# Attention of a sandwich layer: projections issued between key tiles, two heads in the row halves of the array

**Profiler page.** How to read it: one execution, slowest core, us unless ns; L and a number is a source line. 1 busy time by engine, 2 the same in 40 slices (tenths; PEclk the granted TensorE clock), 3 DMA queues, 4 the chain that set the end, 5 groups by cost and what they waited for, 6 DMA issues and landing times. The chain is left out here.

```text
span 2416.7 us, 35587 instructions; the slowest of 8 cores (2400.3 to 2416.7 us)
## 1 busy us (share of the span) xinstructions
PE 2120.6 (88%) x11253; PEld 1053.9 (44%) x11344; DVE 1017.7 (42%) x1432; ACT 1637.3 (68%) x1832; POOL 277.1 (11%) x317
## 2 busy tenths in 40 slices
PE   4999996999999999999999865888979797989875
PEld 3444442444444444444444433463636363645533
DVE  6433652000001000001000566677595959596870
ACT  1344334999999999999999445656556556655542
POOL 1200000110011110000000230001121202021212
PEclk9999997999999999999999987989999999999988
DMA  8995754333332222222110471023545444363546
GB/s 183 136 161 100 131 73 101 72 75 84 84 78 62 62 62 45 49 45 45 32 32 10 138 244 58 18 80 111 170 140 166 140 131 160 113 200 105 184 157 209
DMA packets 192241, 256.42 MB, mean 106 GB/s; under 512 B 80112, under 2 KB 110832, under 8 KB 191040
## 3 DMA queue, kind: packets, MB, share of 16 engines
q1 hardware_dynamic: 143536, 216.67, 33.6%
q0 software_dynamic: 48528, 37.47, 9.7%
HBM read 228.18 MB, written 50.59 MB: 115 GB/s over the span
## 5 line engine op out<-in xcount | busy, mean ns | idle before, releaser
L755 ACT ACTIVATE Ab<-pf 128x1536 bf16<-128x1536 f32 (+1 forms) x683 | 922.8, 1525 | 21.2 <-PE pf L723 16.9
L706 PE MATMUL pf<-QTa,KTa 65*128 65x512 bf16 x2048 | 556.3, 380 | 29.7 <-DMA QTa<-C 17.6
L723 PE MATMUL pf<-Ab,Vb 128*65 128x512 bf16 x2048 | 554.6, 380 | 10.8 <-DVE Osb L777 10.8
L1257 ACT ACTIVATE T<-pf 128x512 f32<-128x512 f32 x480 | 261.5, 605 | 106.7 <-PE pf L1090 41.6
L723 PEld LDWEIGHTS pf<-Ab,Vb 128*65 128x65 bf16 x2048 | 226.1, 111 | 242.7 <-issue 23.8
L706 PEld LDWEIGHTS pf<-QTa,KTa 65*128 65x128 bf16 x2048 | 160.0, 96 | 336.4 <-issue 246.4
L777 DVE COPY Osb<-pf 65x1024 f32<-65x1024 f32 x32 | 39.1, 1221 | 601.3 <-PE pf L723 601.3
L1153 PE MATMUL pf<-ring,hrT 128*128 128x512 bf16 x510 | 137.8, 396 | 50.3 <-DMA ring<-s_fw 49.3
L394 PE MATMUL pf<-XnT,wT 128*128 128x512 bf16 x748 | 178.2, 382 | 3.3 <-DVE XnT L445 1.3
L1085 PE MATMUL pf<-CW,HL 128*128 128x512 bf16 x458 | 138.6, 412 | 19.5 <-ACT T L1257 17.5
L532 ACT ACTIVATE sqt<-Kst 128x512 bf16<-128x512 bf16 x64 | 40.3, 629 | 155.9 <-DVE Kst L470 144.3
(11 more groups left out here) (228 smaller groups left out, 2483.3 us busy)
## 6 DMA issues: line engine op xcount, KB each, us to landing
ring<-s_fw SPq DMA_DIRECT2D x384, 256.0 KB, 5.0
xt<-xb SPq DMA_DIRECT2D x32, 512.0 KB, 15.5
s_v<-Vst SPq DMA_DIRECT2D x8, 1040.0 KB, 15.7
Vb<-s_v SPq DMA_DIRECT2D x16, 520.0 KB, 7.6
s_kt<-Kst SPq DMA_DIRECT2D x8, 1024.0 KB, 9.4
KTa<-s_kt SPq DMA_DIRECT2D x16, 512.0 KB, 7.0
rb<-s_rc SPq DMA_DIRECT2D x32, 256.0 KB, 4.5
f2f<-fw SPq DMA_DIRECT2D x16, 512.0 KB, 6.6
```

What stands on the lines that cost most here:

```text
L706: mm = t.matmul(bank(u % 6), KTa[bi][0:65, kt * 128:(kt + 1) * 128], QTa[bi][0:65, q0:q0 + 512], start=True, stop=True)
L723: mm = t.matmul(bank(6 + hf)[0:65, :], Vbv[:, kt, :], Abuf[n % 4][:, u % 3 * 512:u % 3 * 512 + 512], start=kt == 0, stop=kt == 31)
L755: a.activation(out=Abuf[n % 4][:, 0:w], in_=bank(3 * (n % 2), 3)[:, 0:w], func=AF.Exp, scale=0.125) \
L1257: a.activation(out=TS[slot][:, hf * 512:(hf + 1) * 512], in_=bank(n % 4), func=func) \
```

**Starting point.**

- time, median of 3 (range): 2456.05 us (2416.5 to 2552.84)
- the profiled execution, its own time: 2418.26 us
- span of its slowest core (all cores 2400.3 to 2416.7): 2416.7 us
- PE, ACT, DVE busy in the span: 2120.6, 1637.3, 1017.7 us
- granted TensorE clock, 400 to 1200 us: 1.00
- PE and ACT busy, 400 to 1200 us: 781.64 and 781.54 us
- PE busy, 0 to 60 and 120 to 340 us: 27.26 and 213.39 us
- DMA, 0 to 60 us: 183 GB/s
- first and last exponential of attention: 394.9 and 1337.8 us

**Task.**

```python
h = layernorm(x)
qkv = einsum('bsd,ed->bse', h, qkv_w) + qkv_b          # q, k, v: 16 heads of 64
scores = einsum('bhqe,bhke->bhqk', q, k) / sqrt(64)
attn = softmax(scores)
o = einsum('bhqk,bhke->bhqe', attn, v)                  # heads joined again to 1024
x = x + layernorm(einsum('bsd,ed->bse', o, proj_w) + proj_b)
x = x + layernorm(ffn(layernorm(x)))                    # mixture of experts, two steps, refine; not changed
```

**Modification.** The first two stages become one. Before attention only the normed tokens (turned, now kept in SBUF: `XnT`, 8 x 4096 columns) and the projections of the first pair of heads (V of the first two pairs) are made; nothing of Q, K and V goes through DRAM. Attention then works on pairs of heads: a step is 128 keys by 512 queries of two heads, 1024 steps in all. Its two score matmuls have 64 rows each, one head in rows 0 to 63 of the array and the other in rows 64 to 127. Its values are four matmuls of 64 rows, the keys cut in two halves, with 64 columns of values beside 64 of ones. The exponential takes 1024 columns and gets the bound as a bias. Between the steps TensorE is fed pieces of the next pair's projections, also in row halves of 256 columns: 4 pieces (8 matmuls) of a K or Q unit in a step, 5 or 6 of a V unit, with a step that is fed nothing behind each unit. Sums of squares for the bound (N units) are fed too. The values of step p-1 are issued in the pass of step p, half ahead of the scores of p+2 and half behind the fed pieces. Loads of the feed-forward's weights move to the last pair.

```diff
-        def values(n, ahead):
-            t.wait_ge(sem["a_exp"], n + 1)
...
-                mm = t.matmul(bank(6 + hf)[0:65, :], Vbv[:, kt, :], Abuf[n % 4][:, u % 3 * 512:u % 3 * 512 + 512],
-                              start=kt == 0, stop=kt == 31)
+    for j in range(7):
+        jv = j // 2 * 2 + 2
+        queue_unit("WK", j + 1, 0)
+        queue_unit("WQ", j + 1, 0)
+        for i in range(13):
+            if i < 12:
+                queue_unit("K" if i < 8 else "Q", j + 1, i % 8)
+            if i in (1, 2) and j % 2 == 0 and jv < 8:
+                queue_unit("WV", jv + i - 1, 0)
+            if 3 <= i < 11 and jv < 8:
+                queue_unit("V", jv, j % 2 * 8 + i - 3)
+            if i >= 1:
+                queue_unit("NK" if i <= 8 else "NQ", j + 1, (i - 1) % 8)
+        first_of.append(len(units))
...
+    def spread(j):
+        at_step = 1
+        for n in range(first_of[8 + j], first_of[9 + j]):
+            cuts = {"K": (0, 4, 8, 12, 16), "Q": (0, 4, 8, 12, 16), "V": (0, 6, 11, 16)}.get(units[n][0], (0, 1))
+            for k0, k1 in zip(cuts, cuts[1:]):
+                if k1 == cuts[-1] and at_step % 32 == 0:
+                    at_step += 1
+                fed[j, at_step] = (n, k0, k1)
+                at_step += 1
+            if units[n][0] not in ("WK", "WQ", "WV"):
+                at_step += 1
+        assert at_step <= 128, at_step
...
+        def piece(n, k):
+            kind, j, i = units[n]
+            if k == 0 and n >= first_of[8]:
+                t.wait_ge(sem["v_e"], n)
...
+            elif kind in ("K", "Q"):
...
+                c0, kc = (0 if kind == "K" else 128), k % 8
+                if k == 8:
+                    t.wait_ge(sem["t_cr"], cross_no[n] + 1)
+                for r in range(2):
+                    s = (k // 8 + r) % 2
+                    mm = t.matmul((lo, hi)[s][:, 0:256], wkqv[64 * r:64 * r + 64, kc, c0:c0 + 128],
+                                  XnTv[64 * r:64 * r + 64, kc, i * 512 + s * 256:i * 512 + s * 256 + 256],
+                                  start=k == 0, stop=k == 15)
...
+        def scores(p):
+            j, qb, kt = p // 128, p // 32 % 4, p % 32
+            if p >= 2:
+                t.wait_ge(sem["a_exp"], p - 1)
...
+            for a in range(2):
+                mm = t.matmul(bank(2 * (p % 2) + a), Kp[j % 2][64 * a:64 * a + 64, kt * 128:(kt + 1) * 128],
+                              Qp[j % 2][64 * a:64 * a + 64, qb * 512:(qb + 1) * 512], start=True, stop=True)
+            mm.then_inc(sem["t_qk"], 1)
+
+        def values(p, turn):
+            j, kt = p // 128, p % 32
+            for r in range(2):
+                a = (p + turn + r) % 2
+                mm = t.matmul(bank(4 + a), Vpw[64 * r:64 * r + 64, j % 4, kt, 64 * a:64 * a + 128],
+                              Abuf[p % 4][64 * r:64 * r + 64, a * 512:(a + 1) * 512],
+                              start=kt == 0 and turn == 0, stop=kt == 31 and turn == 1)
+            return mm
+
+        def values_first(p):
+            t.wait_ge(sem["a_exp"], p + 1)
+            if p % 32 == 0 and p > 0:
+                t.wait_ge(sem["v_s"], p // 32)
+            values(p, 0).then_inc(sem["t_av1"], 1)
+
+        def values_second(p):
+            t.wait_ge(sem["t_av1"], p + 1)
+            values(p, 1).then_inc(sem["t_av"], 1)
...
+        for p in range(NP + 1):
+            if p >= 1 and p % 32 != 1:
+                values_first(p - 1)
+            if p + 2 < NP:
+                scores(p + 2)
+            if (p // 128, p % 128) in fed:
+                n, k0, k1 = fed[p // 128, p % 128]
+                for k in range(k0, k1):
+                    piece(n, k)
+            if p % 32 == 1:
+                values_first(p - 1)
+            if p >= 1:
+                values_second(p - 1)
...
+            a.wait_ge(sem["t_qk"], p + 1)
+            if p >= 4:
+                a.wait_ge(sem["t_av"], p - 3)
+            a.activation(out=Abuf[p % 4], in_=bank(2 * (p % 2), 2), func=AF.Exp, scale=0.125,
+                         bias=nshift[:, p // 32:p // 32 + 1]).then_inc(sem["a_exp"], 1)
...
+        def lift(s):
+            v.wait_ge(sem["t_av"], 32 * (s + 1))
+            if s > 0:
+                v.wait_ge(sem["v_na"], 2 * s)
+            v.tensor_copy(Ssum, bank(4, 2)).then_inc(sem["v_s"], 1)
```

More of the change, by code:

```diff
@@ L14 @@
 TOK = 2048
-QS = 1024
 NG = 8
@@ L115, in build_nc @@
[L115 to L128, removed]
@@ L139, in build_nc @@
[L139 to L146, removed]
+    Kp = [nxt("Kp%d" % i, S, BF16) for i in range(2)]
+    Qp = [nxt("Qp%d" % i, TOK, BF16) for i in range(2)]
+    VP = place[0]
+    Vp = nxt("Vp", 4 * 32 * 192, BF16)
@@ L147, in build_nc @@
+    AB = place[0]
+    Abuf = [nxt("Ab%d" % i, 1024, BF16) for i in range(4)]
+    wst = [nxt("wst%d" % i, 1024, BF16) for i in range(2)]
+    Ssum = nxt("Ssum", 1024, F32)
+    RB = place[0]
+    rb = nxt("rb", 512, F32)
+    sqt = [nxt("sqt%d" % i, 512, BF16) for i in range(2)]
+    iwbc = nxt("iwbc", 1024, F32)
+    f2f = nxt("f2f", 512, F32)
+    f2b = nxt("f2b", 512, BF16)
+    onesb = nxt("onesb", 128, BF16)
+    qm = nxt("qm", 12, F32)
     dn = nxt("dn", 8, F32)
     rc = nxt("rc", 8, F32)
-    iwbc = nxt("iwbc", 1024, F32)
@@ L232, in sems @@
             sem[n] = nc.alloc_semaphore(n)
[L236 to L240, removed]
+    sems("v_const", "g_iota", "v_ident", "d_bias", "d_fbias", "d_spw", "v_mv", "a_rs", "v_nm", "a_xn", "t_tr", "a_tr",
+         "t_u", "v_e", "v_sq", "v_bd", "g_ns", "t_qk", "a_exp", "t_av1", "t_av", "t_cr", "v_s", "d_dn", "v_rc", "d_rc", "d_rb", "v_o", "v_na", "a_sw",
+         "g_ones", "g_zero", "d_iw", "d_f2l", "g_f2", "d_f2s", "d_wt", "d_bc")
+    for k in range(2):
         sems("d_w%d" % k)
@@ L270, in tr_tok @@
[L270 to L293, removed]
@@ L295, in pre_sync, with queue_unit @@
-    def pre_sync(e):
-        for rt in range(4):
+    NP = 1024
+    units, first_of, weight_order = [], [0], []
+    def queue_unit(kind, j, i):
+        if kind in ("WK", "WQ", "WV", "P"):
+            weight_order.append(len(units))
+        units.append((kind, j, i))
+    for c in range(8):
+        if c == 0:
+            queue_unit("WK", 0, 0)
+            queue_unit("WV", 0, 0)
+            queue_unit("WV", 1, 0)
+            queue_unit("WQ", 0, 0)
+        queue_unit("K", 0, c)
+        queue_unit("V", 0, 2 * c)
+        queue_unit("NK", 0, c)
+        if c < 4:
+            queue_unit("Q", 0, c)
+        queue_unit("V", 0, 2 * c + 1)
+        if c < 4:
+            queue_unit("NQ", 0, c)
+        first_of.append(len(units))
@@ new lines, in build_nc, with unit_pieces @@
+    for k in range(8):
+        queue_unit("P", k, 0)
+    unit_no = {u: n for n, u in enumerate(units)}
+    square_no = {u: n for n, u in enumerate(u for u in units if u[0] in ("K", "Q"))}
+    square_sum = [unit_no["N" + u[0], u[1], u[2]] for u in units if u[0] in ("K", "Q")]
+    cross_no = {unit_no[u]: m for m, u in enumerate(u for u in units if u[0] in ("K", "Q", "V"))}
+    def unit_pieces(n):
+        return 16 if units[n][0] in ("K", "Q", "V") else 1
+    fed = {}
+    def spread(j):
[10 more added lines that the diff above has]
+        assert at_step <= 128, at_step
@@ new lines, in unit_bank, with quarter, made, normed @@
+    def unit_bank(n):
+        return (6, 2, 4)[n % 3] if n < first_of[8] else 6
+    for j in range(7):
+        spread(j)
+    for k in range(8):
+        fed[7, 12 * k + 12] = (first_of[15] + k, 0, 1)
+    def quarter(c, i):
+        lo, hi = max(first_of[c], 4), first_of[c + 1]
+        return range(lo + (hi - lo) * i // 4, lo + (hi - lo) * (i + 1) // 4)
+    def made(j):
+        return first_of[8 + j]
+    def normed(j):
+        return unit_no["NQ", j, 3] if j > 0 else unit_no["NK", 0, 7]
@@ L297, in pre_sync, with weight_rows, att_sync @@
+    def weight_rows(n):
+        kind, j, i = units[n]
+        if kind == "P":
+            return proj_w[j * 128:(j + 1) * 128, :]
+        r = {"WQ": 0, "WK": 1024, "WV": 2048}[kind] + j * 128
+        return qkv_w[r:r + 128, :]
+    def att_sync(e):
+        for rt in range(8):
             e.dma_start(out=xt[:, rt * 1024:(rt + 1) * 1024], in_=xb[rt * 128:(rt + 1) * 128, :]) \
                 .then_inc(sem["d_xt%d" % rt], 16)
-        e.dma_start(out=qkvb_pp, in_=qkv_b.rearrange("(c p) -> p c", p=128),
-                    allow_slow_non_contiguous=True).then_inc(sem["d_bias"], 16)
@@ L301, in pre_sync @@
[L301 to L305, removed]
+            if rt == 1:
+                e.dma_start(out=qkvb_pp, in_=qkv_b.rearrange("(c p) -> p c", p=128),
+                            allow_slow_non_contiguous=True).then_inc(sem["d_bias"], 16)
@@ L306, in pre_sync @@
+        for rt in range(8, 32):
+            e.wait_ge(sem["a_xn"], rt - 7)
+            e.dma_start(out=xt[:, (rt % 8) * 1024:(rt % 8 + 1) * 1024], in_=xb[rt * 128:(rt + 1) * 128, :]) \
+                .then_inc(sem["d_xt%d" % (rt % 8)], 16)
```

(269 more changed lines are left out.)

548 lines of the change are left out of this document (126 added, 422 removed).

**Estimate beforehand.** Token loading was to bound the first stage, TensorE just above ScalarE attention. From 2418 us, the first exponential comes some 275 us earlier, attention takes 1020 against 943, and 15 us are charged: 2235 us, range 2160 to 2340.

**Outcome.** Faster: a run takes 1.5% less time than it did.

The changed kernel takes 0.985 of the time before (95% interval 0.981 to 0.989). Its profiled execution took 2380.27 us, with a span of 2378.7 us on the slowest core; before it was 2418.26 and 2416.7. So 38 us were gained; the forecast of 2235 us was a gain of 183.

What follows compares the result with a forecast made beforehand.

Steps and rivals of the forecast that it cites:

- The direction: Whole kernel: faster than 2418 us, at 2235; faster by over 2% given 0.87, within 2% 0.05, slower 0.08.
- the row halves run side by side: Attention steps: scores cost one matmul of 0.22 us instead of two, values two; 0.66 us a step, 84 us a pair.
- The strongest rival: Attention: row halves do not overlap, a step costs 1.32 us, attention about 1850 us, kernel 3070; slower as a whole given 0.08.
- the milder rival: Attention: weight loads of about 0.1 us hold back only the fed 256-column pieces, adding up to 170 us, ending near 2400.
- 0.92 to 0.96 us for 1024 columns: ScalarE in attention: spacing of exponentials, read off the shortest one before the change; about 120 us for a pair of heads.
- TensorE's share of a fed pair: Attention: steps 84 us, twenty fed units 36, sums and turned weights 4; 125 us a pair, just above ScalarE.
- The lifts: Attention: four lifts of about 1 us each per pair, bringing six pairs to 129 us and the last two to about 122.
- The first stage: Ahead of attention: 16.8 MB of tokens at 183 GB/s set its length, 92 us, about 120 with start and end.
- The 15 us charged for weight loads at the end: Charge for weight loads crowded into the last pair and for bubbles around fed units: 15 us.

**Why the prediction was wrong.**

**The main cause.** The forecast was 2235 us, the time 2380. The change shortens the work ahead of attention by 226 us (first exponential at 168.4 us instead of 394.9) and lengthens attention by 189 (1132 us instead of 943), and the difference is nearly all of the 38 us gained. The forecast had 275 and 77 for the two: attention came out 112 us longer than its 1020, the stage ahead of it 48 us longer than its 120. Attention grew because two limits take turns in it. Where nothing is fed, ScalarE sets the pace at 0.997 us for an exponential of 1024 columns; where a K or V unit is fed, TensorE sets it at 1.09 to 1.5 us a step. With the exponential's bias operand taken out, attention lost 30 us on a core of undisturbed clock; with 4 of 16 pieces fed, 51; with both, 122, which makes it shorter than forecast.

**The direction, and that the row halves run side by side, were right.** The gain is clear of noise (ratio 0.985, 0.981 to 0.989), though not the gain of over 2% that was given 0.87. The strongest rival was that the row halves would not overlap, with 3070 us. The trace rules it out: eight matmuls of 64 rows and 256 columns, four in each half, took 0.44 us, 0.11 for each two, which is what was charged for a piece. Weight loads did not hold the pieces back either. The Trainium skill's page "TensorEngine Tiling (Array Packing)", under "Key Properties", says that tiles work independently and can load weights and multiply in parallel; the trace agrees, with that 0.11 us. So the milder rival, in which weight loads hold back the fed pieces and the kernel ends near 2400 us, came close to the time by another cause.

**The exponential was mis-sized.** I forecast 0.92 to 0.96 us for 1024 columns; it is 0.997, 58 us more in 1024 exponentials than my 0.94. I had read it off the one exponential of 1024 columns in the trace before, which had no bias operand, and did not price the operand that the diff adds. Without it the spacing fell to 0.906 us, just under my range, which was one for an exponential without it. (The 1.32 us that I read for 1536 columns is 19.84 / 15; the last of those 15 has 1024 columns, and the starts lie 1.34 apart.) Of the 93 us that this freed on ScalarE attention got back only 30, as TensorE set the pace in most of the rest. Put into the kernel before, where the exponentials were as dense, the same operand alone made the kernel slower by 2.4% (1.7 to 3.1) and attention 56 us longer. The Trainium skill's page "ScalarE: Activation LUTs", in its section "What ACT_TABLE_LOAD costs", gives about 93 ns for each [128,1] pointer operand; the runs agree, 1.115 us against 1.02 with 1024 columns and 1.54 against 1.45 with 1536.

**TensorE's share of a fed pair was mis-sized, and so was the way the two limits add.** This is the larger miss. I added TensorE's work over a pair, 125 us, took the larger of that and ScalarE's 120, and had 129 with the lifts. On the core of undisturbed clock a pair of heads fed K, Q and V took 142.7 us, and still 140.5 with the operand taken out, when ScalarE was faster than I had forecast. A run of eleven steps fed a K, a V and a sum unit took 11.92 us, against 11.0 of ScalarE alone and 11.1 of TensorE by my prices. Part of the 0.8 us, some 0.5, is two waits inside TensorE that I left out: a fed V unit's second half waits for the first, which made one step 1.51 us instead of 1.2, and a step's second values wait for its first, about 0.1 us in two of the three steps fed nothing. The rest is waits of one engine for the other: the scores of step p+2 wait for the exponential of step p, so TensorE can make up time in a step fed nothing when it is late (0.76 us), but cannot run further ahead (1.00 us, with a wait for ScalarE), and ScalarE waited 0.40 us for scores at each return. That removing either limit alone gave 30 and 51 us and both 122 shows that they cover each other.

**The lifts were about right.** They were charged 1 us each. In the changed kernel ScalarE waited 34 us ahead of the fifth exponentials of the 32 stretches of 32 steps, 31 of which follow a lift, and with both limits eased 39.5.

**The first stage was mis-sized by 48 us.** I took the load of the tokens as its limit, 92 us and 120 with both ends; VectorE waited only 11 us for them (waiter, releaser, total us, times, longest):

```profile
DVE bst L677 <- DMA xt<-xb: 11.3, 3, 7.2
```

What bounds it is a chain through the engines, chunk by chunk: TensorE waited 40 us for the last turned tile of a chunk, which ScalarE copied only behind the next chunk's reciprocal deviation. With those two swapped that wait fell to 5 us and the first exponential came at 152 us. A lower granted clock belongs to it, 0.80 to 0.85 from 60 to 160 us, where TensorE keeps stopping; in these stretches (length, busy time of PE, PEld, DVE, ACT and POOL, granted clock, DMA) no engine is full:

```profile
60.00:100.00 40.00, 28.89 (x358) 20.62 (x356) 23.26 (x46) 19.72 (x22) 0.00 (x0) 0.80 0.40 116
100.00:160.00 60.00, 42.28 (x544) 30.03 (x538) 34.61 (x71) 33.02 (x36) 0.00 (x0) 0.85 0.27 74
```

The timeline shows one stop and what it costs, a wait of 4.84 us and then, at a granted clock of 0.57 from 114.6 to 118.2 us, 16 matmuls in 1.89 us that took 1.05 ten us earlier:

```profile
104.02 1.05 PE L513 MATMUL pf<-XnT,wkq 64*128 64x256 bf16 x16
...
114.61 1.89 PE L513 MATMUL pf<-XnT,wkq 64*128 64x256 bf16 x16 [4.84 <-ACT XnT L630]
```

What keeps the stage from 152 to my 120 was not tried.

**The 15 us charged for weight loads at the end were not needed there.** The stages behind attention took 1076 us, as before (1078). That the misses of attention and of the first stage, 160 us, became 145 in the time is due to this charge.

**What to carry to other kernels.**

When a stage is fed with other work, price its steps and the waits inside them, not only its sum: with a look-ahead of two steps the slack of one step pays for the next only in part, and eleven steps that asked 11.1 us of TensorE by its work and 11.0 of ScalarE took 11.9. Before work is moved under an engine that is already full, read every operand of that engine's new instruction: here a bias of one column per partition cost 0.09 us in each of 1024 instructions. And when two limits lie close together, take each away alone and both at once; either alone looks small.

**What the runs showed of the hardware that was not expected.**

A bias operand costs ScalarE the same 0.09 us whether the exponential has 1024 or 1536 columns, and back to back almost all of it stays visible: 0.997 us against 0.906 in the spacing of 1024 columns, 1.42 against 1.34 in that of 1536.

The granted clock after the same first stage differs between cores of one execution. With the bias operand taken out, core 0 had 0.81 between 169 and 300 us and core 5 had 0.97, and attention on core 0 ended 23 us later. It lies between the two levels of 1.2 and 2.4 GHz (0.50 and 1.00), and steadily: core 0 stood at 0.81 from 182 to 345 us and then at 1.00, while core 5, its TensorE as busy, had 1.00 from 182 us on. Cores 1, 2, 3, 6 and 7 had 0.80 or 0.81 between 169 and 300 us too, core 4 had 0.97. What sets it off on some pairs of cores was not found out.
